# An adaLN feed-forward chain on one core: the combined weight matrix M by Strassen's seven products

**Profile.** The page is one execution under the profiler, slowest core; times in us unless marked ns, Lnnn a source line. Parts: engine busy times, 40 slices in busy tenths (PEclk is TensorE's granted clock), DMA queues, the critical chain, the costliest instruction groups (busy, mean ns, idle before and its releaser), DMA issues.

```text
span 325.3 us, 4118 instructions
## 1 busy us (share of the span) xinstructions
PE 320.0 (98%) x1532; PEld 267.9 (82%) x1532; DVE 184.4 (57%) x418; ACT 93.7 (29%) x164; POOL 30.4 (9%) x23
## 2 busy tenths in 40 slices
PE   8999999999999999999999999999999999999996
PEld 6688888888888888988888888898898898888884
DVE  4855176454630499868808816826844853871621
ACT  2965243333431534323203202311311320320000
POOL 0268150202210000000000000000000000000000
PEclk9999999999999999999999999999999999999999
DMA  7693022022011436174064064053233315310012
GB/s 286 253 320 111 1 66 64 1 64 66 24 40 66 133 129 221 39 226 162 2 226 161 2 194 170 26 162 131 97 114 144 131 58 197 135 64 34 32 46 83
DMA packets 16661, 36.48 MB, mean 112 GB/s; under 512 B 2818, under 2 KB 3842, under 8 KB 16642
## 3 DMA queue, kind: packets, MB, share of 16 engines
q1 hardware_dynamic: 16640, 36.22, 32.2%
q10 hardware_dynamic: 2, 0.00, 0.0%
HBM read 27.83 MB, written 8.39 MB: 111 GB/s over the span
## 4 chain that ended last, share of the span: by engine, by line
PE 96%; DMA 2%; DVE 0%; issue 0%; SPq 0%; ACT 0%
PE ps L1050 47%; PE ps L988 9%; PE ps L987 9%; PE ps L990 9%; PE ps L1039 9%; PE ps L1061 2%; PE ps L1059 2%; PE ps L1060 2%; DMA lora<-in_lora_ab 2%; PE ps L934 1%; PE ps L931 1%; PE ps L925 1%; PE ps L949 1%; PE ps L953 1%; PE ps L958 1%; PE ps L1070 1%
## 5 line engine op out<-in xcount | busy, mean ns | idle before, releaser
L827 DVE TENSOR_TENSOR x_nat<-ps,x_nat 128x512 f32<-128x512 f32 x56 | 38.5, 691 | 72.4 <-PE ps L1061 62.1
L1050 PE MATMUL ps<-diff,x_S 128*128 128x512 f32 x288 | 68.6, 393 | 0.0
L1050 PEld LDWEIGHTS ps<-diff,x_S 128*128 128x128 f32 x288 | 53.5, 188 | 11.0
L987 PE MATMUL ps<-f_hi,w_lo 128*128 128x512 f32 x136 | 52.9, 389 | 0.0
L988 PE MATMUL ps<-f_lo,w_hi 128*128 128x512 f32 x136 | 52.9, 389 | 0.0
L1050 PE MATMUL ps<-direct,x_A 128*128 128x512 f32 x192 | 44.8, 389 | 0.0
L1050 PEld LDWEIGHTS ps<-direct,x_A 128*128 128x128 f32 x192 | 36.0, 188 | 7.5
L413 ACT ACTIVATE x_S<-raw_S 128x512 fp32r<-128x512 f32 x32 | 19.0, 626 | 57.0 <-PE ps L1050 46.5
L990 PE MATMUL ps<-f_hi,w_hi 128*128 128x512 f32 x136 | 33.6, 389 | 0.0
L1039 PEld LDWEIGHTS ps<-aw,raw_A 128*128 128x128 f32 x256 | 30.7, 190 | 0.5
L1039 PE MATMUL ps<-aw,raw_A 128*128 128x136 f32 x256 | 30.9, 279 | 0.0
(11 more groups left out here) (109 smaller groups left out, 334.8 us busy)
## 6 DMA issues: line engine op xcount, KB each, us to landing
raw_A<-in_xt SPq DMA_DIRECT2D x32, 256.0 KB, 3.0
x_nat<-in_xn SPq DMA_DIRECT2D x16, 512.0 KB, 4.0
out_t<-x_nat SPq DMA_DIRECT2D x32, 256.0 KB, 2.2
raw<-in_w_blocks SPq DMA_DIRECT2D x9, 512.0 KB, 3.5
raw<-in_ffn_w SPq DMA_DIRECT2D x8, 512.0 KB, 7.0
lora<-in_lora_ab SPq DMA_DIRECT2D x2, 512.0 KB, 4.6
bias_row<-in_bias SPq DMA_DIRECT2D x1, 512.0 KB, 4.4
aw<-in_a SPq DMA_DIRECT2D x1, 512.0 KB, 5.8
```

The lines of the kernel that those rows point to most:

```text
L827: nc.vector.tensor_tensor(quarter, ps[:, 3 * (q % 2) + bank, :], quarter, add).then_inc(done, 1)
L987: nc.tensor.matmul(dst, lo[:, c, :], f_hi[h][:, c, :], start=(c == 0), stop=False)
L1050: ins = nc.tensor.matmul(dst, x[:, i, c, :], right(RIGHT[name], c, j), start=(first and n == 0), stop=(n == 3 * KH - 1), skip_group_check= ...
```

**Timings so far.**

- Time, median of 3 runs: 327.05 us (327.02 to 327.17)
- the profiled execution: 327.13 us, span 325.3 us
- TensorE matmul busy: 320.0 us (98%), 1532 matmuls
- VectorE busy: 184.4 us (57%)
- ScalarE busy: 93.7 us (29%)
- GpSimd busy: 30.4 us (9%)
- mean granted TensorE clock: 1.0
- chain that ended last: PE 96%, DMA 2%

**Reference program.**

```python
# x (2048 rows, 1024), W, Wf (1024, 1024), fp32
def cond(x):                       # first layer
    logits = x @ Wr.T + 5 * onehot(ids)                 # 8 experts
    gates = softmax over the top 2 logits, else 0
    h = einsum('btd,erd->bter', x, A)                   # rank 16 each
    return x @ W.T + 2 * einsum('bter,bte,eor->bto', h, gates, B)
def ffn(y):                        # second layer, LoRA in every row
    return y @ Wf.T + bias + sum_n 2 * w[n] * (y @ Af[n].T) @ Bf[n].T
out = x + ffn(cond(x))
```

**Modification.** M is no longer made in direct blocks. For each of four row chunks p, seven products of 12 matmuls (depth 512, three terms) are summed in PSUM as the formulas of Strassen and Winograd say; their left operands are V1 to V4 and X22 (sums of blocks of W), their right ones U1 to U4 and Y22 (sums of quarters of F), and T1 to T4 come out of the sums almost directly. BF is made in four parts of 12 matmuls. The U sums are made by VectorE, the V sums of chunk 0 by GpSimd and those of chunks 1 to 3 by VectorE. F's eight weight pieces get buffers of their own and are loaded without waits; W's pieces for the V sums are loaded apart. GpSimd no longer makes the lo parts of F's second half. The orders of all engines are new; the last stage is the same but for its first pair's order.

```diff
+M_LEFT = {"P3": "V4", "P6": "V2", "P7": "V3", "P5": "V1", "P4": "X22"}
+M_RIGHT = {"P3": "Y22", "P6": "U2", "P7": "U3", "P5": "U1", "P4": "U4"}
+M_PRODUCTS = [(0, "P3"), (0, "P6"), (0, "P7"), (0, "P5"), (1, "P3"), (1, "P6"), (1, "P7"), (0, "P4"), (1, "P5"),
+              (2, "P3"), (1, "P4"), (2, "P6"), (2, "P7"), (2, "P5"), (3, "P3"), (2, "P4"),
+              (3, "P6"), (3, "P7"), (3, "P4"), (3, "P5")]
...
 # TensorE
-            first_block()
-            ft(1, 3, 4)
-            m_block(1, two_makers=True)
-            ft(1, 5, 6, 7)
-            m_block(2)
-            pe.wait_ge(ft_added, len(FT_ADDED))
-            m_block(3, arriving=True)
-            for n in range(4, len(BLOCKS)):
-                m_block(n)
+            first_products()
+            ft(1, 3, 4, 5, 6)
+            p2(1)
+            ft(1, 7)
+            p2(2)
+            p1(1)
+            wait_w("B")
+            pe.wait_ge(ft_added, FT_ADDED[1, 5])
+            terms(ps[:, BF_BANK[0], :], b_parts(0), y_parts("Y11"), True, bf_product)
+            p1(2)
+            p2(3)
+
+            pe.wait_ge(bf_copied, 1)
+            terms(ps[:, BF_BANK[0], :], b_parts(1), y_parts("Y21"), False, bf_product)
+            p1(3)
+            m_products(0, "P3")
+            terms(ps[:, BF_BANK[1], :], b_parts(1), y_parts("Y22"), False, bf_product)
+            for p, name in M_PRODUCTS[1:5]:
+                m_products(p, name)
+            terms(ps[:, BF_BANK[1], :], b_parts(0), y_parts("U1"), False, bf_product)
+            for p, name in M_PRODUCTS[5:]:
+                m_products(p, name)
...
+            def terms(dst, left, right, opens, done):
+
+                n = 0
+                for pairs in (((1, 0), (0, 1)), ((0, 0),)):
+                    for c in range(KH):
+                        for i, j in pairs:
+                            ins = nc.tensor.matmul(dst, left(c, i), right(c, j), start=(opens and n == 0),
+                                                   stop=(n == 3 * KH - 1), skip_group_check=True)
+                            n += 1
+                ins.then_inc(done, 1)
...
 # GpSimd
-            for c in range(KD):
-                lo_ft1(c)
-            lo_w(3)
-            for n in range(4, KD + 1):
-                lo_w(n)
+            lo_w("W0", start=KH)
+            lo_w("W1")
+            lo_w("W2")
+            lo_w("B")
+            sum_v(0)
+
+            pool.wait_ge(v_set, 2)
+            lo_u4(0)
+            for p in range(1, KH):
+                pool.wait_ge(m_hi_done, m_made_at(p - 1, "T4"))
+                lo_v(p, "X22")
...
 # VectorE
+            u3(0)
+            u3(1)
+            lo_w3()
+            lo_y("Y22", 0)
+            lo_y("Y22", 1)
+            lo_b11(1)
+            u2(0)
+            lo_v(0, "V4")
+            lo_v(0, "V2")
+            u2(1)
+            lo_y("U3", 0)
+            lo_b11(2)
+            lo_bf_part(0)
+            lo_y("U2", 0)
+            lo_y("U2", 1)
+            set_v(0)
+            lo_b11(3)
+            lo_y("U3", 1)
+            lo_v(0, "V3")
+            lo_y("U1", 0)
+            lo_y("U1", 1)
+            lo_v(0, "V1")
+            sum_v(1)
+            lo_v(0, "X22")
+            lo_v(1, "V4")
+            sum_t2(0)
+            lo_m(0, "T3")
+            u4(0)
+            u4(1)
+            lo_v(1, "V2")
+            lo_v(1, "V3")
+            set_v(1)
+            sum_b22(0)
+            lo_m(0, "T1")
+            lo_bf_part(1)
+            lo_m(0, "T2")
+            lo_y("U4", 1)
+            lo_v(1, "V1")
+            lo_m(0, B22)
+            for p in range(1, KH - 1):
+                sum_v(p + 1)
+                lo_v(p + 1, "V4")
+                sum_b21(p - 1)
+                lo_m(p - 1, "T4")
+                lo_m(p - 1, B21)
+                lo_v(p + 1, "V2")
+                lo_v(p + 1, "V3")
+                sum_t2(p)
+                lo_m(p, "T3")
+                lo_m(p, "T2")
+                set_v(p + 1)
+                lo_v(p + 1, "V1")
+                sum_b22(p)
+                lo_m(p, "T1")
+                lo_m(p, B22)
```

`lo_y`, `u1` to `u4` and `lo_w3` work on 128x1024, the others here on 128x512; `sum_v` is four dependent operations of 128x512, the same on GpSimd and VectorE:

```diff
+                nc.gpsimd.tensor_tensor(v_raw(p, "V3"), v_raw(p, "V2"), v_raw(p, "V1"), ALU.subtract).then_inc(v_summed, 1)
+                pool.wait_ge(v_summed, v_summed_at(p, "V3"))
+                nc.gpsimd.tensor_tensor(v_raw(p, "V1"), v_raw(p, "V1"), v_raw(p, "X22"), ALU.add).then_inc(v_summed, 1)
+                pool.wait_ge(v_summed, v_summed_at(p, "V1"))
+                nc.gpsimd.tensor_tensor(v_raw(p, "V2"), v_raw(p, "V1"), v_raw(p, "V2"), ALU.subtract).then_inc(v_summed, 1)
+                pool.wait_ge(v_summed, v_summed_at(p, "V2"))
+                nc.gpsimd.tensor_tensor(v_raw(p, "V4"), v_raw(p, "V4"), v_raw(p, "V2"), ALU.subtract).then_inc(v_summed, 1)
```

More of the change, by code:

```diff
@@ L56 @@
[L56 to L94, removed]
+B11, B21, B22 = "B11", "B21", "B22"
@@ L102, with m_product_at, m_made_at, m_lo_at @@
 RIGHT = {"P1": B11, "P2": B21, "P3": B22, "P4": "T4", "P5": "T1", "P6": "T2", "P7": "T3"}
+M_PRODUCTS = [(0, "P3"), (0, "P6"), (0, "P7"), (0, "P5"), (1, "P3"), (1, "P6"), (1, "P7"), (0, "P4"), (1, "P5"),
+              (2, "P3"), (1, "P4"), (2, "P6"), (2, "P7"), (2, "P5"), (3, "P3"), (2, "P4"),
+              (3, "P6"), (3, "P7"), (3, "P4"), (3, "P5")]
+M_MADE = [(0, "T3"), (0, "T2"), (0, "T1"), (0, B22)]
+for _p in range(1, KH):
+    M_MADE += [(_p - 1, "T4"), (_p - 1, B21), (_p, "T3"), (_p, "T2")]
+    M_MADE += [(_p, "T1")] if _p + 1 < KH else [(_p, B21), (_p, "T1"), (_p, B22), (_p, "T4")]
+    M_MADE += [(_p, B22)] if _p + 1 < KH else []
+M_LO = M_MADE[:1] + [M_MADE[2], M_MADE[1]] + M_MADE[3:]
+V_SUMS = ("V3", "V1", "V2", "V4")
+V_HI = ("V4", "V2", "V3", "V1", "X22")
+V_LO = {"V4": 0, "V2": 1, "V3": 2, "V1": 3}
+U_SUMS = ["U1", "U1", "U3", "U3", "U2", "U2", "U4", "U4"]
+Y_HI = ["Y22", "Y22", "U3", "U3", "U2", "U2", "U1", "U1", "U4", "U4"]
+Y_LO = ["Y22", "Y22", "U3", "U2", "U2", "U3", "U1", "U1", "U4"]
+def m_product_at(p, name):
+    return M_PRODUCTS.index((p, name)) + 1
+def m_made_at(p, name):
+    return M_MADE.index((p, name)) + 1
+def m_lo_at(p, name):
+    return M_LO.index((p, name)) + 1
+def v_summed_at(p, name):
+    return len(V_SUMS) * p + V_SUMS.index(name) + 1
+def v_hi_at(p, name):
+    return len(V_HI) * p + V_HI.index(name) + 1
+def v_lo_at(p, name):
+    if name == "X22":
+        return p or 5
+    return 4 * p + V_LO[name] + 1 + (p > 0)
+def nth(order, name, q):
+    return [n + 1 for n, k in enumerate(order) if k == name][q]
 def adaln_ffn(nc, xt, xn, ids, w_blocks, wr, a, lora_ab, ffn_w, bias, lora_weights, out):
@@ L109, in adaln_ffn @@
     AX = mybir.AxisListType
[L111 to L115, removed]
+    slot_of = {name: n % RING for n, name in enumerate(W_RING)}
+    loaded = {name: 16 * (n // RING + 1) for n, name in enumerate(W_RING)}
     ctx = ExitStack()
@@ L150, in adaln_ffn @@
         base = -(-nc.sbuf_base // 32) * 32
-        arena = sb("arena", [P, 201 * KB // 4])
+        arena = sb("arena", [P, 204 * KB // 4])
         def at(name, kb, shape, dt=f32):
             return nc.alloc_sbuf_tensor_at(name, shape, dt, offset=base + int(kb * KB))
[L157 to L170, removed]
@@ L180, in adaln_ffn @@
[L180 to L188, removed]
+        M_AT = [0, 28, 84, 56]
@@ new lines, in adaln_ffn @@
+        direct = [at(f"direct{p}", M_AT[p], [P, 2, 3, HALF], f32r) for p in range(KH)]
+        diff = [at(f"diff{p}", M_AT[p] + 12, [P, 2, 4, HALF], f32r) for p in range(KH)]
+        bf = at("bf", 112, [P, NH, 2, HALF], f32r)
+        bf_diff = at("bf_diff", 120, [P, 2, HALF], f32r)
+        t2_raw, b_raw = at("t2_raw", 120, [P, HALF]), at("b_raw", 122, [P, HALF])
+        Y_AT = {"Y22": 124, "Y11": 140, "U2": 140, "U3": 156, "U1": 172, "Y21": 188, "U4": 188}
+        y_hi = {k: at(f"{k}_hi", kb, [P, KH, HALF], f32r) for k, kb in Y_AT.items()}
@@ new lines, in adaln_ffn @@
+        y_lo = {k: at(f"{k}_lo", kb + 8, [P, KH, HALF], f32r) for k, kb in Y_AT.items()}
+        u1_raw = at("u1_raw", Y_AT["U1"] + 8, [P, KH, HALF])
+        f_raw = [[at(f"f_raw{h}{q}", 68 + 28 * h + 4 * q, [P, 1024]) for q in range(KD // 2)] for h in range(NH)]
+        raw = [at(f"raw{n}", 12 + 4 * n, [P, 1024]) for n in range(RING)]
+        w_hi = [at(f"w_hi{n}", 40 + 8 * n, [P, KD, P], f32r) for n in range(2)]
+        w_lo = [at(f"w_lo{n}", 44 + 8 * n, [P, KD, P], f32r) for n in range(2)]
@@ new lines, in adaln_ffn, with m_part @@
+        s_raw = {k: at(f"raw_{k}", kb, [P, HALF]) for k, kb in (("S3", 148.5), ("S1", 150.5), ("S2", 152.5), ("S4", 196))}
+        g_hi = at("g_hi", 154.5, [P, SUBS * P], f32r)
+        x_nat = at("x_nat", 172, [P, 2, SUBS, D])
+        g_lo = at("g_lo", 198, [P, SUBS * P], f32r)
+        bf_diff_raw = at("bf_diff_raw", 199, [P, HALF])
+        halves = [slice(h * HALF, (h + 1) * HALF) for h in range(NH)]
+        def m_part(p, name, i):
+            if name in DIRECT:
+                return direct[p][:, i, DIRECT.index(name), :]
```

(335 more changed lines are left out.)

687 lines of the change are left out of this document (337 added, 350 removed).

**Outcome.** The kernel now needs 2.8% less time.

| | before | after |
|---|---|---|
| Time, median (lowest to highest) | 327.03 us (326.81 to 327.17, 4 runs) | 317.94 us (316.77 to 318.41, 4 runs) |
| Ratio | | 0.9717, 95% interval 0.969 to 0.9745 |
| the profiled execution | 327.13 us, span 325.3 us | 316.77 us, span 315.0 us |
| matmuls, busy | 1532, 320.0 us | 1484, 309.6 us |
| VectorE / ScalarE / GpSimd busy | 184.4 / 93.7 / 30.4 us | 219.4 / 109.8 / 25.3 us |

The change took 9.1 us off, 2.8%.

The account below looks back on a forecast made before the run. It took TensorE, whose matmuls start 0.227 us apart without a gap, to bound the kernel. 327.05 - 10.9 (48 matmuls removed) + 5 (new TensorE waits) = 321.2 us, range 316.3 to 327.5.

Parts of the forecast that it names:

- Removed matmuls: M stage on TensorE: 48 fewer matmuls (384 to 336), all on the path, 48 x 0.227 = 10.9 us saved.
- VectorE just under TensorE: M stage: some 137 VectorE operations at 0.69 us, about 94.5 of 105 us; middle chunk 12.4 us against 13.6 us of matmuls.
- New waits of 5 us: M stage: estimated new TensorE waits as VectorE has little room for hand-overs, adding 5 us to the time.
- two tight places: Stretches of the M stage that looked too tight for VectorE: first chunk's operands, and ahead of second chunk's P6.
- the first chunk's operands at 45 to 55 us: First chunk's V4, U2, U3 and V1, claimed to be needed just when VectorE gets to them.
- the second chunk's P6: Product P6 of the second row chunk: before it, nine VectorE operations (6.2 us) against about 3 us of matmuls.
- GpSimd stretches VectorE: M stage: VectorE operations on two SBUF operands take 2.13 or 0.94 us beside GpSimd instead of 0.69; PSUM reads unstretched.
- The slower side: Whole kernel: waits of over 11 us eat the gain, 329 us; slower by over 0.2% given chance 0.10.
- The prediction's rival: M stage: VectorE becomes the bound throughout, over 11 us of waits, 329 us; slower by over 0.2% given 0.10.
- The rival's price for each meeting with GpSimd: M stage: each GpSimd overlap costs VectorE 1.4 us (2.13 - 0.69), some ten times.

**Why the prediction was right, and where it was too cautious.**

**Measured outcome and its main cause.** The kernel went from 327.03 to 317.94 us because Strassen's products need 48 matmuls of 128x512 fewer for M, on an engine that had no gap in that stage. With just those 48 put back into the changed kernel it took 327.03 us, ratio to before 1.0004 (0.9994 to 1.0013): at the old matmul count everything else in the change adds up to nothing. From the first matmul on F to the batches of x the stage took 104.44 us before and 93.87 us after, and what follows took 209.4 and 209.5 us.

**Removed matmuls, right.** The prediction took 48 x 0.227 = 10.9 us from the start-to-start time of the matmuls. With part of the second chunk's sums left out, so that TensorE never waited, the stage took 93.49 us, 10.95 less than before, and the kernel 316.22 us, 10.8 us less.

**VectorE just under TensorE, right, and near in size.** The prediction counted 137 operations of 128x512 at 0.69 us each, 94.5 us; VectorE was busy 92.0 us of the 105.55 us up to the batches of x, against 57.7 of 115.92 before. Two errors in it nearly cancel. The record of an operation overlaps the next one, so that operations that do not wait for one another start only 0.60 us apart (58.38, 58.99, 59.59, 60.19), and a 128x1024 one takes 1.14 us of the queue. On the other side, those that wait for the one before start up to 0.73 us apart (54.82, 55.53, 56.26), and GpSimd's work stretched others. From 45 to 60 us, with GpSimd at rest, the mean was 0.62 us of busy time for each 128x512, and from 24 us to the end of the stage 0.67 us.

**New waits of 5 us, too many; this is the term that was mis-sized.** They were 0.13 us in the profiled execution of the changed kernel and 0.92 us in one of the same kernel run again. The prediction had named two tight places. At the first, the first chunk's operands at 45 to 55 us, VectorE's part was done 1.1 to 2.6 us before each product in the execution of 316.77 us. At the second, ahead of the second chunk's P6, it set nine operations (6.2 us) against about 3 us of matmuls. The timelines of the changed kernel, VectorE first, show both sides otherwise:

```profile
58.38 0.69 DVE L927 TENSOR_TENSOR diff<-V_raw,diff 128x512 fp32r<-128x512 f32 x1
58.99 0.68 DVE L950 TENSOR_TENSOR t_raw<-ps,b_raw 128x512 f32<-128x512 f32 x1
...
62.46 1.28 DVE L927 TENSOR_TENSOR diff<-V_raw,diff 128x512 fp32r<-128x512 f32 x2
63.66 0.68 DVE L941 TENSOR_TENSOR ps<-minus_p,ps 128x512 f32<-128x512 f32 x1
```

```profile
59.22 0.47 PE L1370 MATMUL ps<-Y_hi,diff 128*128 128x512 f32 x1
...
62.03 0.39 PE L1370 MATMUL ps<-U_hi,b_lo 128*128 128x512 f32 x1
...
64.75 0.39 PE L1370 MATMUL ps<-U_hi,diff 128*128 128x512 f32 x1
```

The nine operations behind the lo part of V4 (58.38) ran from 58.99 to 64.34 us, 5.35 us. Between P3 (59.22) and P6 (64.75) TensorE had 24 matmuls, 5.53 us, and not only P3's 12: a part of BF (62.03) stands between them in the new order. So P6 did not wait, with 0.4 us to spare. The wait came at P3 of the second chunk, a place that the prediction did not name: the lo part of V4 ended at 59.07 us, just before P3 began. That point is truly at its edge: with 2.9 us more VectorE work ahead of it, TensorE's wait grew from 0.92 to 3.82 us and the kernel took 322.94 us.

**The 1.8 us between 10.9 and the 9.1 measured.** The executions on trace show two causes. One of the unaltered changed kernel, 317.56 us, was 1.13 us longer than that of the kernel with part of the sums left out, 316.43 us. The start of P3 in it came 1.31 us after the matmul before instead of 0.227, which makes up nearly all of the difference; its earlier first matmul on F (11.17 against 11.72 us) was lost again by 13.4 us. One with the four sums moved to VectorE, 317.70 us, hardly waited at P3 but began on F at 12.73 us, 1.0 us later. How these two share in the median of 317.94 us stays open, as its slower executions were not profiled.

**GpSimd stretches VectorE, right, and it is not free help.** Beside GpSimd's sums VectorE's 128x1024 operation on two SBUF operands took 2.32 us instead of 1.21, and one reading PSUM in the same stretch (at 39.84 us) took its usual 0.68. With the four sums moved to VectorE the kernel took 316.62 us against 317.55 us (ranges 316.26 to 317.7 and 316.61 to 317.69, so no clear difference): the sums cost VectorE 2.78 us and gave back 3.8 us on the operations that had run beside them. The Trainium skill, SBUF — State Buffer, section "SBUF: two separate sides", says that a VectorE operation with two SBUF inputs and a GpSimd operation share a port pair under an exclusive lock held for a whole instruction. The trace agrees: where GpSimd's sum started first, at 33.05 us, it took 1.30 us and VectorE's operation of 33.07 us took 2.36; where VectorE's started first, at 33.08 us, it took 1.22 us and GpSimd's of 33.40 us took 2.06.

**The slower side.** The prediction's rival had VectorE bind the whole stage, with 11 us of waits and 329 us. VectorE's work is full from 24 to 60 us and 10.8 to 11.9 of 12 us in the stretches from 60 to 96, yet the waits stayed under 1 us. The rival's price for each meeting with GpSimd, 1.4 us, was read from a mean of 2.13 us over unlike operations: three of the four took 2.6 us, and the fourth, with GpSimd idle, 0.69. In the changed kernel the five rows of VectorE between 27 and 42 us that met GpSimd's work took 5.4 us longer in all than the same operations take without it.

**What to carry to other kernels.**

On a stage where the profile shows TensorE without a gap, matmuls taken away pay their start-to-start time in full, as long as the work that replaces them fits on the other engines. Count that work by the distance of starts: here 0.60 us where operations are independent, 0.73 us where each waits for the one before, and about twice as much beside GpSimd's work on SBUF. Then set it, product by product, against all the matmuls that the order puts between, as a total can fit while one place does not. Moving work from a full VectorE to GpSimd did not help here: four sums on GpSimd spared VectorE 2.8 us and took 3.8 us back. VectorE's operation that reads PSUM kept its length beside them, so such work may be the better neighbour; no run here tries it. When the two engines run neck and neck, 2.9 us more on the wrong one cost 5.4 us in the median (317.55 to 322.94), so a little slack ahead of the first critical operand is worth having.

**What the runs showed of the hardware that I had not expected.**

- A wait can cost more than its length. After 3.82 us without a matmul the granted clock was 0.50, 1.2 GHz, in the stretch that followed; matmuls started 0.43 us apart, then 0.227 us again from about 66 us on. After a wait of 0.92 us it stayed at 1.00, 2.4 GHz. The four executions with the added work fall into two pairs: mean granted clock 0.995 at 320.96 and 321.59 us, 0.989 at 324.29 and 324.75 us; only that at 321.59 us was profiled. The Trainium skill, TensorE: Matmul & The Clock Gate, section "What's actually happening", has the same two levels, idle at 1.2 GHz and busy at 2.4 GHz. The trace agrees, with 0.50 behind the long wait and 1.00 behind the short one.
- The same first GpSimd sum took 1.30 us in one execution and 2.06 us in another of the same program, as it started 0.02 us before VectorE's operation in the one and 0.32 us behind it in the other; 0.35 us of difference in the arrival of a load became 1.1 us at the end of four sums.
- Dependent operations of one engine cost it: 0.73 us from start to start where each waits for the one before, 0.60 us where not.
